# Slice weights: the bias of the logits as a one-row product on TensorE, in place of an addition on VectorE

### What does this kernel compute?

```python
x_mid = (x @ W_x + b_x).reshape(B, N, H, D).transpose(0, 2, 1, 3)
temp = jnp.clip(temperature, 0.1, 5.0)
slice_weights = jax.nn.softmax((x_mid @ W_slice + b_slice) / temp, axis=-1)
slice_norm = slice_weights.sum(axis=2)
slice_token = jnp.einsum('bhnc,bhng->bhgc', fx_mid, slice_weights)
```

### Which lines change?

The one row `bxs[0:1, :]` is added to the logits by a third product into the same bank, with a row of ones as its weights; it comes first and opens the sum. VectorE's addition is gone, the maximum and the subtraction read the bank, and the subtraction alone writes `lg`. The chain of VectorE's own waits has three links a tile in place of four.

```diff
             def tile(t, u):
-                link.at(t, 4)
+                link.at(t, 3)
...
                 dve.wait_ge(s_lg, t + 1)
-                l3 = heads(lg[:, u % 2, :])
-                link(v.tensor_tensor(lg[:, u % 2, :], bank[2 + u % 2][0:NP_, :], bxs[0:NP_, :], ALU.add))
+                l3 = heads(bank[2 + u % 2][0:NP_, :])
                 link(v.tensor_reduce(mx[:, u % 2, :], l3, X, ALU.max))
-                v.tensor_tensor(l3, l3, bcast(mx[:, u % 2, :].unsqueeze(2), [NP_, H0, G]),
+                v.tensor_tensor(heads(lg[:, u % 2, :]), l3, bcast(mx[:, u % 2, :].unsqueeze(2), [NP_, H0, G]),
                                 ALU.subtract).then_inc(s_sub, 1)
...
                 pe.wait_ge(s_ztr, t + 1)
                 wait(pe, s_sub, t - 1)
+                mm(bank[2 + u % 2][0:NP_, :], c.ones[0:1, 0:NP_], bxs[0:1, :], start=True, stop=False)
                 for k in range(2):
                     r = mm(bank[2 + u % 2][0:NP_, :], ztr[:, u % 2, k * NP_:(k + 1) * NP_], wxs[:, k, :],
-                           start=k == 0, stop=k == 1)
+                           start=False, stop=k == 1)
                 r.then_inc(s_lg, 1)
```

### Where does the old version spend its time?

How to read it: one execution, slowest core, us unless ns; L and a number is a source line. 1 busy time by engine, 2 the same in 40 slices (tenths; PEclk the granted TensorE clock), 3 DMA queues, 4 the chain that set the end, 5 groups by cost and what they waited for, 6 DMA issues and landing times. The chain is left out here.

```text
span 3063.4 us, 55793 instructions
## 1 busy us (share of the span) xinstructions
PE 1980.1 (65%) x15426; PEld 1428.3 (47%) x15426; DVE 1771.4 (58%) x3515; ACT 977.5 (32%) x3085; POOL 1574.9 (51%) x1527
## 2 busy tenths in 40 slices
PE   5350000087888888788778759985666666548997
PEld 2240000044444444655634338875666666536664
DVE  7630000055555545567569968869999998674332
ACT  1000000044444444233233310005666666312332
POOL 3877777677766767000000046627777776003554
PEclk8555555589888878789889979998999999759999
DMA  4100000066655656300011169958777777052333
GB/s 151 47 5 7 6 7 6 28 210 204 197 193 191 192 188 182 66 8 19 2 40 34 36 147 255 235 133 275 230 230 234 227 230 196 3 174 70 57 55 47
DMA packets 175335, 368.94 MB, mean 120 GB/s; under 512 B 41736, under 2 KB 104443, under 8 KB 172920
## 3 DMA queue, kind: packets, MB, share of 16 engines
q1 hardware_dynamic: 104456, 212.58, 22.4%
q0 software_dynamic: 70768, 155.01, 19.9%
HBM read 259.29 MB, written 108.16 MB: 120 GB/s over the span
## 5 line engine op out<-in xcount | busy, mean ns | idle before, releaser
L622 POOL DMA_INDIRECT g<-z_rows,dst_all x464 | 441.8, 952 | 184.1 <-issue 133.0
L355 POOL DMA_INDIRECT rec_sorted<-rec_in,row x416 | 425.4, 1023 | 169.9 <-issue 130.7
L2078 POOL DMA_INDIRECT e_g<-y_rows,dst_all x348 | 405.2, 1164 | 164.0 <-issue 97.2
L2090 ACT ACTIVATE e_ohs<-e_oh,rec 128x64 f32<-128x64 f32 x1392 | 345.0, 334 | 201.0 <-DVE e_oh L2105 196.2
L2167 PE MATMUL bank<-e_prod,e_oh 128*64 128x128 f32 x928 | 190.8, 289 | 194.0 <-DVE e_prod L2123 194.0
L805 DVE TENSOR_TENSOR acc<-acc,bank 128x129 f32 x464 | 134.5, 290 | 297.6 <-PE bank L868 206.7
L868 PE MATMUL bank<-g,oh 128*64 128x129 f32 x1856 | 225.3, 327 | 118.9 <-DVE acc L805 97.0
L644 POOL DMA_INDIRECT far<-y_rows,dst_all x116 | 136.0, 1173 | 298.7 <-DVE mx_qt L1808 252.4
L829 PE MATMUL bank<-ident,e_attr 128*128 128x128 f32 x29 | 10.4, 358 | 410.2 <-ACT e_attr L719 410.2
L778 DVE MEMSET acc<- 128x6579 f32 x1 | 5.5, 5541 | 402.4 <-issue 402.4
L868 PEld LDWEIGHTS bank<-g,oh 128*64 128x64 f32 x1856 | 111.4, 151 | 265.7 <-issue 143.1
(11 more groups left out here) (439 smaller groups left out, 5073.9 us busy)
## 6 DMA issues: line engine op xcount, KB each, us to landing
w_rows<-e_wout SPq DMA_DIRECT2D x116, 512.0 KB, 3.2
e_w<-w_rows SPq DMA_DIRECT2D x116, 512.0 KB, 4.0
mx_shf<-q_rows SPq DMA_DIRECT2D x192, 125.0 KB, 6.5
e_g<-g_rows SPq DMA_DIRECT2D x29, 512.0 KB
g_rows<-far POOLq DMA_DIRECT2D x14, 1024.0 KB, 8.8
ex_w<-in_L_ffn_W SPq DMA_DIRECT2D x16, 512.0 KB, 10.2
g<-z_rows,dst_all POOLq DMA_INDIRECT x464, 3.4
rec_sorted<-rec_in,row POOLq DMA_INDIRECT x416, 2.1
```

What stands on the lines that cost most here:

```text
L355: nc.gpsimd.indirect_dma_start(out=c.rec_dram, out_offset=bass.IndirectOffsetOnAxis(ap=row[0:n, t:t + 1], axis=0), in_=rec_in[0:n, t, :], ...
L622: nc.gpsimd.indirect_dma_start(out=slots[j % UN], out_offset=None, in_=table, in_offset=bass.IndirectOffsetOnAxis(ap=c.dst_all[:, j:j + 1] ...
L2078: nc.gpsimd.indirect_dma_start(out=g[:, u, :], out_offset=None, in_=c.y_dram, in_offset=bass.IndirectOffsetOnAxis(ap=c.dst_all[:, j:j + 1] ...
L2090: r = nc.scalar.activation(ohs[:, u % 8, d, :], oh[:, u, :], ACT.Copy, scale=flat(rec, j)[:, R_SH + 1 + d:R_SH + 2 + d])
```

### How long did it take before?

| | before |
|---|---|
| time, median of 3 | 3061.3 us |
| the profiled execution, its own time | 3065.09 us |
| its span | 3063.4 us |
| mean granted TensorE clock | 0.819 |
| TensorE (PE) busy, whole span | 1980.1 us (65%) |
| VectorE (DVE) busy, whole span | 1771.4 us (58%) |
| ScalarE (ACT) busy, whole span | 977.5 us (32%) |
| first and last start of the addition of the bias (L1149) | 1332.6 and 1427.3 us |

### What was expected?

The prediction took TensorE to bound the stage, VectorE just behind: 21.5 us for the third products less about 2 us of relief gives +19.5 us, 3061.3 to 3081 us, with 3066 to 3095 us in 8 of 10 cases.

### Did it help?

The kernel now needs 0.95% more time.

The changed kernel takes 3090.05 us (median of 8 runs, 3080.31 to 3092.87) against 3056.28 us for the kernel before in the same comparison (8 runs, 3048.62 to 3072.02). The ratio is 1.0095, with a 95% interval of 1.0079 to 1.0112: slower by some 29 us, where 19.5 us had been forecast. (The two medians of 8 lie 33.8 us apart, the top of that interval; from the median of 17 later runs of the kernel before, 3061.2 us, it is 28.9 us.) The profiled execution of the changed kernel took 3084.07 us, its span is 3082.3 us and its mean granted clock 0.821 (before: 0.819).

The account below looks back on a forecast made before the run.

Parts of the forecast that it names:

- The likelier miss that had been named: Whole kernel: earlier runs lie 16 us apart, as much as the effect, and could carry it under 0.5%; chance within 0.5% 0.25.
- TensorE as the bound, VectorE just behind: Middle of the stage's loop: TensorE sets the pace, busy 24.00 of 24 us, with VectorE at 22.64.
- The way to a faster kernel that had been named: Loop: one-row product cheap, TensorE's starts slack, VectorE sets pace; up to 17.1 us off, 3044 us; faster by over 0.5% 0.04.
- Nothing for the reads of PSUM: VectorE's maximum and subtraction reading PSUM instead of SBUF: no added cost, since the removed addition read PSUM too.
- 21.5 us for 25 one-row products of 0.86 us each: TensorE's third product of 512 columns a tile: costs as much as each other product despite one row, adding 21.5 us.
- About 2 us off in the first tiles, for VectorE's relief: First tiles, before any tokens' products, TensorE idle 2.4 us: VectorE's shorter work saves about 2 us there.
- The tail unchanged: Stage's end, three or four tiles' worth of tokens' products and transposes on TensorE: stays as it is.

### Why the prediction came out too low, on the right side

The forecast was 3081 us, range 3066 to 3095, slower by over 0.5% with a chance of 0.71. Measured: 3090.05 us (ratio 1.0095, 1.0079 to 1.0112). The direction and the cause held; one term of the sum, TensorE's, was sized a third too small: 21.5 us, where the steady pace gives 25 x 1.24 = 31.0 us. The range reached up to 3095 us and so took in a miss of 9 us. The likelier miss that had been named, that the scatter of the runs would carry the effect under 0.5%, didn't come: the whole interval lies above it.

**The main cause of the slowdown.** TensorE already set the pace of this loop, and the change gives it 1.24 us more a tile: 5.33 us in place of 4.09 us from one tile's logits to the next. Of the 1.24 us, 0.86 us is the time of 512 more columns, and 0.38 us is the change from products of 125 or 128 rows to one of a single row and back. With the bias product made 128 rows high, same columns and same result, a tile took 4.95 us, the stage 147.2 us in place of 157.7 us, and the kernel 1.0056 times the one before (1.0032 to 1.0081).

**TensorE as the bound, VectorE just behind.** This held: TensorE had been busy for 24.00 of 24 us in the middle of the loop, VectorE for 22.64. With VectorE's relief alone and no bias product the tile stayed at 4.09 us, VectorE waited 0.70 us in each, and the kernel took 3058.11 us, 0.9994 times the one before (0.9979 to 1.0008). The way to a faster kernel that had been named, VectorE setting the pace and 17.1 us coming off, is thereby out.

**Nothing for the reads of PSUM.** This held: the maximum took 691 ns out of PSUM and 686 ns out of SBUF, the subtraction 691 and 692 ns.

**21.5 us for 25 one-row products of 0.86 us each.** This step missed. That a row costs what its columns cost is true of the product: two one-row products in a row cost exactly 0.86 us more than one. But it leaves out what stands on both sides. In the kernel before, TensorE loads the next product's weights while the last product still streams. At a change of height the two don't overlap: the load for the logits begins together with its product, where with 128 rows it began 0.43 us ahead. The two changes together cost 0.38 us a tile, 0.19 us each. The Trainium skill, TensorEngine Tiling (Array Packing), Key Properties, says that a change of tiling mode drains TensorE. The same page of the Trainium skill, Available Configurations, names 32, 64 and 128 rows as the heights of the modes. If a product of a single row runs in another mode than one of 125 or 128 rows, which no trace here shows, it drains the engine twice; the 0.38 us for the pair, gone with 128 rows, fit that. The Trainium skill, TensorE: Matmul & The Clock Gate, LDWEIGHTS (loading the stationary operand), says that a load's time depends on its columns and not on its rows; the traces agree, with 185 ns a load for one row and 192 ns for 128, so a short load gave nothing back.

**About 2 us off in the first tiles, for VectorE's relief.** The size held, the reason only in part. The stage with the 128-row product, which has the relief and no change of height, is 147.2 - 128.1 = 19.1 us longer than before, against 21.5 - 2 = 19.5 us forecast; the relief alone, with no bias product, shortened the stage by 1.7 us. But with the one-row product alone, and VectorE's addition kept, TensorE's idle time in the 16 us around the first tiles was already down to 16.00 - 15.30 = 0.70 us from the 16.00 - 13.63 = 2.37 us before. Most of the 2 us is thus TensorE's new product filling TensorE's own idle time; the relief adds some 0.6 us.

**The tail unchanged.** This held. From the last tile's tokens' products in the loop to the last copy of the sums it is 1437.0 - 1427.1 = 9.9 us before and 1470.5 - 1460.6 = 9.9 us after.

**The account.** From the stage's start to the first tokens' products: 32.0 us before, 36.0 us after, 4.0 us more. From there to the last tile's, 21 tiles: 1427.11 - 1340.90 = 86.2 us before, 1460.63 - 1348.79 = 111.8 us after, 25.6 us more. The tail adds nothing. Together that is 29.6 us, against 29 us for the measured ratio's 0.95% of the kernel. The 4.0 us of the start are about 4 x 1.24 = 5.0 us for its four tiles, less the 2.4 us of idle time that went, plus some 1.6 us for the clock: the full level came 2.2 us after the start of the loop's first logits product before (1331.7 against 1329.55) and 5.4 us after the start of the first bias product now (1339.0 against 1333.58), and 3.2 us more at half the clock lose half of that. The stage with the 128-row product is 10.5 us shorter: 25 x 0.38 = 9.5 us for the heights, and about 1 us net at the start, where the changed kernel stayed longer at the lower clock (the last section has the rows).

### What carries over to other kernels?

Before moving a pass from VectorE to TensorE, read from the starts in the timeline whether TensorE has gaps to take it; here it was full, and 0.68 us less on one engine bought nothing against 1.24 us more on the other. A product with one row took as long for its columns as any other here, plus 0.19 us for the change of height on each side, with neighbours of 125 or 128 rows: where it must be made, try it padded to the height of its neighbours (weights of one row of ones and zeros below, so that the sum is the same). That gave back 10.5 us of the 29.6 us here, and the kernel was still slower than with VectorE's addition. The busy share of a window shows the bound but not such a change; the distance from the start of a load to the start of its product does.

### What did the runs show of the hardware that had not been expected?

- A product's duration in the trace depends on whether its load ran ahead: 1.02 us for the pair of records with the load ahead, 1.12 us without, for the same 512 columns.
- The granted clock moved with these small changes. In the kernel before it was at 0.65 over the 4 us in which the first logits begin, and full (2.4 GHz) in the 16 us after; in the changed kernel it stayed at the lower of its two levels, 1.2 GHz (0.50), over the same 4 us and was at 0.93 in the next 16. Over those 4 us it was at 0.50 in all three kernels with one-row products, and at 0.65, 0.64 and 0.61 in the kernel before, the relief alone and the 128-row form. The windows of before and of after:

```profile
1328.90:1332.90 4.00, 3.84 (x10) 1.79 (x9) 1.03 (x3) 0.00 (x0) 0.00 (x0) 0.65 0.00 0
1332.90:1348.90 16.00, 13.63 (x51) 7.72 (x50) 15.45 (x29) 6.92 (x13) 0.00 (x0) 1.00 0.00 0
```

```profile
1332.80:1336.80 4.00, 3.84 (x7) 1.42 (x7) 0.77 (x2) 0.00 (x0) 0.00 (x0) 0.50 0.00 0
1336.80:1352.80 16.00, 16.00 (x44) 6.89 (x44) 11.21 (x21) 7.03 (x13) 0.00 (x0) 0.93 0.00 0
```

- With two one-row products a tile, the clock fell in the middle of the loop although TensorE had no gap before it (0.93 over 26 us, and again 0.79 over the 8 us from 1422); one tile's logits then ran 1406.29 - 1402.86 = 3.43 us up to the next products in place of 1.82. The window of that kernel:

```profile
1384.00:1410.00 26.00, 26.00 (x88) 14.75 (x88) 12.80 (x24) 8.44 (x16) 0.00 (x0) 0.93 0.00 0
```

  Falls came in two of the three kernels with one-row products, the other being the one with VectorE's addition kept; in the changed kernel the clock only rose later. The kernel before, the relief alone and the 128-row form held the full clock through the loop. There is one trace of each, so that one-row products cause the late rise or the falls is not shown. Its share of the result is small, some 1.6 us of 29.6 us in the changed kernel's profiled execution.
- Which heights count as a change was not tried beyond 1 against 125 and 128 rows.
